# Idle matrix products as their own thread of TensorE's program order, and norms placed ahead of clears on VectorE, in a two-layer decoder on eight cores

## The diff under test

TensorE: the pair of idle products in front of each group is taken out; idle products become a thread "I" with one product a step, 57 of them, written into the bank of the next exponential scores once that bank has been read. All four order strings are new. VectorE: the constants `own` and `own4` are made before the presets of K, and the two clears come as three pieces each, each one a step of the preparation. The order string of VectorE now has the norm steps (A, B) after four preparation steps, instead of after seven.

```diff
--- before.py
+++ after.py
@@ -73,7 +73,7 @@
 PARTS_BEFORE = (None, 0, 3, 7)
 CTX_N = {1: 1, 3: 2}
 PREPARED = {of: i + 1 for i, of in enumerate(("idle", "V0", "tri", "ones", "V1", "identb", "V3", "select16", "first", "V2", "K2", "window", "ternary"))}
-DVE_PREPARED = {of: i + 1 for i, of in enumerate(("pair", "own_pair", "K1", "K3", "own", "select8"))}
+DVE_PREPARED = {of: i + 1 for i, of in enumerate(("pair", "own_pair", "own", "K1", "K3", "select8"))}
 
 
 K_LOADS = {1: 16 * 2 * PARTS, 3: 16 * PARTS}
@@ -88,23 +88,20 @@
 OWN_DVE, OWN_ACT = (0, 1), (2, 3)
 
 
-IDLE = 2
 ORDER = {
     "tensor":
-        "AAAKKAAKKAAAAAAAAAAAAABAAABAAAAXXXBXAXXXNXEXXEBEXBNXEEXEBBBBXEXENXVXEXEXNEXVXAEXEXEXEXEXNVVXXAEXAAEXEXNEAAAEEV"
-        "ENAEXAEAEVEEAANVEEAAEEAXXAXVXXNBEBNXEBEXXEVNBEEBNEEVVVABBAAABABAAAAXXBXXBXNXBBXEXEBXEXBENXEVXEEXXNEEXNEVNEXEEE"
-        "ANEEVVVVABBABBBBBBBXXAXXXXANXXEEAEENEEXEEVVBABABABEBNAABBBKBVBB",
+        "AAAKKAKKAAAAAAAAAAAAAAAAABAAAAAXXBXBXXXIXNXEEXBEXEIXBXNVXEKEBBXEXBENXBXEXEXENXEVXEXEXAEEXVVNXAEXAEAXEENXXAEAEA"
+        "ANVXEAEXAVEXAEAIEENAAEEAXEXAXEXVNXVXNXBEEXENEIBEVBNEVEEVIVBAIBIIABAIBIIIAIABAAIBAXIAXXBXBXXNBBEEXBXBXXEENXXEEV"
+        "ENEXXENEXXEENVEENVEEAVVVIBIIIABIBIIIIAIIBIBIBIBBIXXABXXXIXIXANXEEAENEIIEEEEVVBIIIBBIIXIIIBBIAIIVBAINIIAIEIIIIA"
+        "BBIIIBIBAB",
     "vector":
-        "PPPPPPPABABPPPPAAAPAKAKPAAAAAAAAPPAPPBAPAAXXXBXXXXNXBXXNXBXXXXXNXXXXNKXXXXKNXXXAXXAAXXNAAANAAXANAAAXXXAXNBXXNB"
-        "XBXNNBBABAABABBXXXXBBNXXXBXXXNBXXXNXXNNXNABBBBAAXXXXXXNKXXNNAAABXBBABBBAABBB",
+        "PPPPABABPPPAAAKPAPPKPAAPAAAAAAAPPPPAPPAPAPPPBAXXXXXXBNXBXXXXNBXXXXNXXXXNXXXKXXNAXXAXNAXXAANAAAXAXXANAAKXXAXXXN"
+        "XXNBXNNBBABABABABBXBXXXBBXNXBXXXXNBXKXNXXNXXNNABBBABAXXXXXXXNXNAAXBNBBABBABAABBB",
     "scalar":
-        "AAPAAAAKKPKAPKKKKKABAAAKBKAAKEBEEBEEBEPEEEBEEEEEEEAAEEAEEAEEEAEEEEAEAAEEAAEEAABEBEEEBEEEEBAAABAAPBBBABBEEEEBBE"
-        "EEEEEEEAKEEEEBABBBBBAAEEEEEEEEBABAEABBBBB",
+        "AAPAAAAKKKAKPPKKAKABKKAAKABAKEEBEEBEEEBEEEEPEBEEEEAEAEEAEEAEAEEAEAPAEEEAAEAEEAEBEEEEBEEEEABABAABABABBBBEBEBKEE"
+        "EEEEEEEEAEEEEBABBBBABAEEEEEEEEBBBBAABBABE",
     "gpsimd":
-        "PPPPABPPPPPPPPBPPKPPKKPPAABPNPPPANNPKPNPPPNPNPPPAPBPPNANPAPNNNBNKPPABAPNNPNNBNNPPBANPNPBAANABBBBAB",
+        "PPPPPABPPPPPPPPPPABKPPPKPPKKPAPNBPNNPBPNPAPPPPNNKPPPANANPPNANNNPBABNBANPNNPNNBABAPPNPNPPPAABBNBBAB",
 }
 
 
@@ -537,6 +534,17 @@
                     T_.transpose(bank(C[t]).bitcast(BF16)[:, 0:P], nm[:, q % 2, :], identb[:]).then_inc(sem("nm_turned"), 1)
                     yield
 
+            def idle_products():
+                pe.wait_ge(sem("prepared"), PREPARED["idle"])
+                for _ in range(ORDER["tensor"].count("I")):
+                    n = exp_units[0]
+                    pe.wait_ge(*((sem("probs_ready"), n - 1) if n >= 2 else (sem("first_probs"), 8)))
+                    mm(bank(EB[n % 2]), idle[:, 0:P], idle[:], start=True, stop=True)
+                    yield
+            exp_units = [0]
             def exponentials():
                 for n, (q, u) in enumerate(UNITS):
                     p, t, g = FOURS[q]
@@ -549,10 +557,6 @@
                         pe.wait_ge(sem("masks_ready"), 2)
                     dst = bank(EB[n % 2])
                     if u == 0:
-                        pe.wait_ge(sem("prepared"), PREPARED["idle"])
-                        for _ in range(IDLE):
-                            mm(dst, idle[:, 0:P], idle[:], start=True, stop=True)
 
                         pe.wait_ge(sem("q_shifted"), q + 1)
                     if p == 1:
@@ -567,6 +571,7 @@
                             ins = mm(dst[:, at:at + P], K[p][:, b, tile_of(kt)], Q[p][:, a, tile_of(t)],
                                      start=p == 3 and kt == 0, stop=True, skip_group_check=True)
                     ins.then_inc(sem("exp_scores"), 1)
+                    exp_units[0] = n + 1
                     yield
 
             def value_sums():
@@ -810,7 +815,7 @@
                 yield from layers(t)
 
             take_turns(ORDER["tensor"], {"A": tile(0), "B": tile(1), "K": context(), "X": maxima(), "N": turn_maxima(),
-                                         "E": exponentials(), "V": value_sums()})
+                                         "E": exponentials(), "V": value_sums(), "I": idle_products()})
 
         @block.scalar
         def _(act):
@@ -1159,6 +1164,10 @@
                 ins.then_inc(sem("dve_prepared"), 1)
                 V_.scalar_tensor_tensor(own_pair[:], own_low[:, 0:4:2], -1.0, own_high[:, 0:4:2], ALU.mult, ALU.subtract).then_inc(sem("dve_prepared"), 1)
                 yield
+                link(V_.tensor_reduce(own[:], ident[:].rearrange("p (h e) -> p h e", e=8), AX.X, ALU.add))
+                V_.tensor_reduce(own4[:], own[:].rearrange("p (r i) -> p i r", i=4), AX.X, ALU.add).then_inc(sem("dve_prepared"), 1)
+                yield
                 dve.wait_ge(sem("dve_prepared"), DVE_PREPARED["pair"])
                 for m in range(2):
                     ins = V_.tensor_copy(K[1][:, m:8:2, :].bitcast(F32), pair[:, 0, 2 * m, :].bitcast(F32).unsqueeze(1).to_broadcast([P, 4, SK // 2]))
@@ -1174,17 +1183,13 @@
                     else:
                         done(ins)
                     yield
-                link(V_.memset(sel_k8[:], 0.0))
-                yield
-                link(V_.memset(sel_q8[:], 0.0))
-                yield
-                dve.wait_ge(sem("ident_ready"), 1)
-                link(V_.tensor_reduce(own[:], ident[:].rearrange("p (h e) -> p h e", e=8), AX.X, ALU.add))
-                V_.tensor_reduce(own4[:], own[:].rearrange("p (r i) -> p i r", i=4), AX.X, ALU.add).then_inc(sem("dve_prepared"), 1)
-                yield
+                for sel_ in (sel_q8, sel_k8):
+                    for part in range(PARTS):
+                        done(V_.memset(sel_[:, part], 0.0))
+                        yield
 
                 ident8 = ident[:].rearrange("p (a d) -> p a d", d=8)
+                dve.wait_ge(steps.sem, steps.n)
                 for q_part, lo, hi, step in ((0, 0, 24, 3), (0, 24, 40, 2), (0, 40, 48, 1), (1, 1, 24, 3), (1, 25, 40, 2), (2, 2, 24, 3)):
                     done(V_.tensor_copy(sel_q8[:, q_part].rearrange("p a (r x) -> p (a r) x", r=2)[:, :, lo:hi:step], ident8))
                     yield
```

## What the kernel has to compute

```python
x = x + linear_attention(norm(x))              # 16 heads, causal, phi = elu + 1
x = x + cross_attention(norm(x), ctx, mask)    # 16 heads of 8, 512 keys
x = x + experts(norm(x))                       # top 2 of 8, gated
x = x + window_attention(norm(x))              # 16 heads of 8, causal, window 128
x = x + cross_block(norm(x), ctx)              # 8 heads of 16, softmax - lambda * softmax,
                                               # then ln1, relu ffn (512), ln2
x = x + ternary_ffn(norm(x))                   # rms norm, up to 512, gelu, rms norm, down
```

## The kernel as it stood

| | |
|---|---|
| Time, median of 3 runs | 183.32 us |
| Profiled execution's own time | 183.25 us |
| Its span, slowest core (core 1) | 181.5 us |
| Spans of all cores | 177.2 to 181.5 us |
| Mean granted TensorE clock, cores | 0.877 to 0.910 |
| TensorE matmul busy | 139.3 us (77%) |
| VectorE busy | 111.7 us (62%) |
| ScalarE busy | 74.4 us (41%) |
| GpSimd busy | 69.5 us (38%) |
| Chain that ended last | PE 57%, DVE 19%, issue 11%, POOL 8%, ACT 3% |

### One profiled run, no edit

One profiled execution on the slowest core, in us unless ns is written; L12 is line 12 of the kernel. 1 busy time (PEld: TensorE's weight loads), 2 busy tenths in 40 slices (PEclk: granted clock), 3 DMA queues, 4 the chain that ended last, 5 costly groups with the idle time before them and its releaser, 6 DMA issues.

```text
span 181.5 us, 4022 instructions; the slowest of 8 cores (177.2 to 181.5 us)
## 1 busy us (share of the span) xinstructions
PE 139.3 (77%) x1433; PEld 95.6 (53%) x1433; DVE 111.7 (62%) x350; ACT 74.4 (41%) x163; POOL 69.5 (38%) x195
## 2 busy tenths in 40 slices
PE   0069995676999998999998397999954898586282
PEld 0047452443766755568754274876733576385181
DVE  6856597258977779753769759964323775532511
ACT  3046641413755535458543123675611356611010
POOL 6093830008285488073363133263701164020301
PEclk9999999559999999999999859999995699975555
DMA  5998253000018000000000000000000000000000
GB/s 122 194 270 280 82 146 114 0 0 2 4 43 161 4 5 0 4 0 4 0 4 0 2 0 2 4 0 5 0 4 0 0 0 4 0 0 0 2 18 14
DMA packets 3940, 6.77 MB, mean 37 GB/s; under 512 B 1032, under 2 KB 2960, under 8 KB 3728
## 3 DMA queue, kind: packets, MB, share of 16 engines
q1 hardware_dynamic: 3488, 6.04, 12.2%
q10 hardware_dynamic: 432, 0.46, 1.7%
HBM read 5.59 MB, written 0.92 MB: 36 GB/s over the span
## 4 chain that ended last, share of the span: by engine, by line
PE 57%; DVE 19%; issue 11%; POOL 8%; ACT 3%; POOLq 1%; DVEq 0%; ACTq 0%
PE ps L627 8%; PE ps L590 7%; PE ps L567 6%; PE ps L517 6%; PE ps L555 4%; DVE mx L1033 3%; PE ps L559 3%; POOL roots L324 3%; PE ps L684 2%; PE ps L758 2%; PE ps L617 2%; PE ps L470 2%; PE ps L703 2%; PE ps L485 2%; DVE stats L974 1%
## 5 line engine op out<-in xcount | busy, mean ns | idle before, releaser
L875 ACT ACTIVATE probs<-ps 128x512 f32<-128x512 f32 (+1 forms) x64 | 34.7, 571 | 21.9 <-PE ps L567 21.4
L324 POOL TENSOR_TENSOR roots<-mv,power 128x1 f32<-128x1 f32 x14 | 7.9, 565 | 59.7 <-DVE mv L976 59.6
L517 PE MATMUL ps<-K,Q 128*128 128x512 bf16 (+2 forms) x80 | 24.4, 353 | 3.9 <-DVE mx L1033 2.0
L1031 DVE CUSTOM_DVE_ANT_0 junk<-ps,maskq_add 128x512 bf16<-128x512 f32 x32 | 21.4, 689 | 5.5 <-PE ps L517 5.4
L567 PE MATMUL ps<-Q,K 128*128 128x128 bf16 x240 | 23.1, 219 | 0.6 <-ACT probs L875 0.5
L567 PEld LDWEIGHTS ps<-Q,K 128*128 128x128 bf16 x240 | 18.1, 98 | 9.2 <-ACT probs L875 0.9
L1033 DVE TENSOR_REDUCE mx<-ps 128x1 f32<-128x512 f32 (+2 forms) x32 | 18.9, 619 | 6.4 <-PE ps L517 6.2
L470 PE MATMUL ps<-ident,hn 128*128 128x128 f32 x10 | 3.8, 384 | 18.1 <-DVE hn L986 18.0
L826 ACT COPY hT<-ps 128x128 f32<-128x128 f32 x14 | 3.7, 265 | 32.4 <-PE ps L470 32.4
L590 PE MATMUL ps<-probs,V 128*32 128x128 f32 x480 | 16.0, 275 | 0.0
L450 POOL CAST nm<-mx 128x4 bf16<-128x4 f32 x20 | 3.9, 193 | 28.8 <-DVE mx L1033 15.2
(11 more groups left out here) (204 smaller groups left out, 286.0 us busy)
## 6 DMA issues: line engine op xcount, KB each, us to landing
W<-weights_dram SPq DMA_DIRECT2D x2, 512.0 KB, 11.5
W<-weights_dram SPq DMA_DIRECT2D x1, 896.0 KB, 11.0
k_store<-ctx_parts SPq DMA_DIRECT2D x6, 128.0 KB
rows<-rows_dram SPq DMA_DIRECT2D x1, 516.5 KB, 10.9
K<-k_store SPq DMA_DIRECT2D x2, 192.0 KB
K<-k_store SPq DMA_DIRECT2D x3, 128.0 KB, 5.9
K<-k_store SPq DMA_DIRECT2D x1, 384.0 KB, 4.8
cT<-ctxT_dram ACTq DMA_DIRECT2D x1, 256.0 KB, 3.1
```

Of the source, the lines that this page charges most:

```text
L324: G.tensor_tensor(roots[:, t, 0:1], mv[:, t, 2:3], power[:, 0:1], ALU.pow).then_inc(sem(f"root_ready{t}"), 1)
L517: ins = mm(dst[:, i * keys:(i + 1) * keys], Q[p][:, a, tile_of(t)], K[p][:, b, 0:keys], start=p != 2, stop=True, skip_group_check=True)
L875: A.activation(probs[:, n % PROBS, 0:width_of(n)], bank(EB[n % 2])[:, 0:width_of(n)], ACT.Exp, scale=SCALE[FOURS[q][0]]).then_inc(sem("pro ...
L1031: ins = V_.tensor_tensor_reduce(junk[:, n % 2, :], b, maskq_add[:, t, :], 1.0, NEG_EXP, ALU.add, ALU.max, to)
```

## Expected

TensorE, nearly always busy from 44 to 150 us, carries the chain; in thin stretches it waits for norms and runs partly at low clock. 183.3 - 2 - 2 - 2 - 3.5 = 173.8, said as 174.5 us for friction; range 169 to 180.5.

## Measured

Change in run time: -5.9%.

The changed kernel takes 171.84 us (median of 4 runs, 171.22 to 173.24), the kernel before 183.29 us beside it: a ratio of 0.941, 95% interval 0.932 to 0.951. The profiled execution took 171.99 us, its slowest core (core 3) spans 170.2 us, and the cores lie between 167.8 and 170.2 us. Their mean granted clock is 0.953 to 0.967, where it was 0.877 to 0.910. In some executions a few cores or a whole die run at a lower granted clock (one of the kernel before took 195.84 us, with four cores at 0.77 to 0.78), and the times and ratios here leave such executions out except where all of them are named.

The account below looks back on a forecast made before the run.

Parts of the forecast that it names:

- Start: Start of the chain: the two whole clears go behind the first norms, two small reductions come ahead; about 2 us saved.
- the condition that the forecast named: At the start: the saving of about 2 us holds unless the first weights land too late.
- Dense stretches: Dense TensorE work: some 20 of 40 idle products leave places where they delayed real work, about half felt; 2 us saved.
- only 2 of the new products stand before the twentieth score group: Dense stretches: of 57 new idle products only 2 come before the twentieth score group, most of them in thin stretches.
- Thin stretches: At 100 to 110 us and near 140 us: idle products hold the clock; 2 us saved together, after the fillers' cost.
- The clock mechanism: Thin stretches and tail: idle products fill TensorE's waits, so real work runs at full instead of low clock.
- the way to a slower kernel that the forecast named: Thin stretches and tail: fillers fail to hold the clock, some 15 land on the chain; 187 us, slower 0.11.
- Tail: After 160 us: full clock gives 6 us less; after fillers ahead of ready work and unfilled gaps, 3.5 us counted.
- the first tile's square sums: Tail: these sums, 1.50 us between the second tile's layers, now stand in a gap, counted as an additional gain.

## Afterwards

### Why the prediction was right, and where it was not

The prediction, 174.5 us with a range of 169 to 180.5 us, named four sources: an earlier start, fewer idle products in the dense stretches, a clock held in the two thin stretches (in which few scores are ready), and one held in the tail. The kernel took 171.84 us, from 183.3 us. The main cause is where the idle products stand. With all else of the change kept and the old pairs in front of each group of scores, the kernel took 184.15 us; with no idle product 178.86 us; with the 34 new ones ahead of the tail 174.88 us; with the 23 of the tail as well 171.84 us. So 7.0 of the 11.5 us come from the new fillers, through TensorE's clock. Of the rest, leaving out the pairs in the old order gives 0.8 us, and the new start and the new order of the real work together 3.5 us (182.38 to 178.86 us, both kernels without any idle product). The new start alone, on the old kernel, gave 2.7 us in the five shorter of ten executions and 1.2 us over all ten. The new order was not run by itself.

The total came out better than its parts. The forecast gave 2, 2, 2 and 3.5 us to start, dense stretches, thin stretches and tail; by the medians of the cores these became 3.5, 4.5, 1.7 and 1.6 us shorter. Two misses upwards and one downwards partly cancel, and that is luck.

**Start: forecast 2 us, measured 3.5 us to the first maxima.** The mechanism was right: the norms no longer stand behind the two clears. The sum counted only the clears (1.34 and 1.35 us) and missed that the presets of K for the last attention block, 0.66 us on the same chain, and 0.6 us of idle time beside the clears also went. The chain behind the norms was not as unbroken as the forecast took it to be: with the new start alone the second `hn`, the last step of the norms, ended 3.7 to 4.1 us earlier and the first maxima came 3.4 us earlier. And the condition that the forecast named, weights that land too late, came true on two of eight cores of that kernel (first maxima at 45.4 and 46.0 us instead of 40.1 to 40.6), but on no core of the changed one.

**Dense stretches: forecast 2 us, measured 4.5 us.** The forecast took some 20 of the 40 old idle products as leaving places where they delayed real work, and half of that as felt. The two things it left out are the order around them and what happens behind. Taken out of the old order alone, the pairs made the dense stretches 1.9 us shorter, but the kernel only 0.8 us: between the 13th and the 18th transposed maxima TensorE was busy all of 16.4 us with them and 14.9 of 16.0 us without, so their places became waits there, and the tail lost its clock on five cores instead of one (24.3 us for 22.1 by the medians). Put back into the new order, the pairs cost 5.3 us of the kernel's time, 3.1 and 2.4 us in the dense stretches. So the 4.5 us are a gain of order and pairs together. The statement that only 2 of the new products stand before the twentieth score group was misread: 2 stand before the twentieth single unit of exponential scores, and 34 before the twentieth group.

**Thin stretches: forecast 2 us, measured 1.7 us against the kernel before, and 4.0 us for the fillers in the new order.** The clock mechanism was right, the rest not. Without fillers the new order is slower in the second thin stretch than the old one (19.8 us at a clock of 0.69 to 0.73, against 17.9 us at 0.81); the fillers bring the clock to 1.00 and the stretch to 17.0 us. The forecast also took both stretches as one kind. In the first the clock was held on five cores (16.9 us) and lost on three (19.1 us), the slowest core among them: there the window from 100 to 110 us has the clock of before, 0.66. Without any filler this stretch takes 18.0 to 18.3 us in the same order, so fillers that do not hold the clock cost those three cores about 0.9 us: the way to a slower kernel that the forecast named, real, but only here.

**Tail: forecast 3.5 us, measured 1.6 us by the medians, 4.9 us from slowest core to slowest core.** The clock mechanism was right: the 23 fillers are worth 3.0 us of the kernel's time, and eight products on the chain took 2.09 us without them and 1.16 or 0.98 us with them. The size was not. The forecast read the tail of the one core of the kernel before whose clock was lowest there (24.7 us at 0.63; the median was 22.1 us). It also counted as a further gain that the first tile's square sums (1.50 us) leave the chain. They do, but without fillers the tail in the new order took 23.2 us, 1.1 us more than before, at a clock of 0.67 to 0.74 instead of 0.73 to 0.79 (one core 0.63), so this gain does not show by itself. The count of fillers was too low as well: the forecast spoke of 32 for the thin stretches and the tail together, and the order has 11 and 17 in the thin stretches and 23 in the tail.

The Trainium skill, on the page TensorE: Matmul & The Clock Gate, section "Part 1: The HAM clock gate", says that "the default state is throttled, and activity releases the throttle". The runs here agree: the tail's 23 products, whose results nobody reads, take the clock of the tail from 0.74 to 1.00 on the slowest cores.

### What to carry to other kernels

A product that keeps the clock up is worth its place only where real work after it would run at the low clock: look for stretches with a granted clock near 0.5 to 0.8 and put the fillers into the waits there, and take them out of stretches that have 1.00 anyway. Then see whether the clock was held on every core: where it was not, the fillers cost about 0.9 us of an 18 us stretch here. What an instruction costs on the chain is not what its removal gives back: 40 products of 0.215 us were worth 0.8 us in one order and 5.3 us in another, so try the removal in the order in which it will stand, and look at the stretches behind it too, whose clock can change. Read the clock of every core; the slowest is often the one whose clock fell, and its tail is not the median's.

### What the runs showed of the hardware

**The same instructions, the same waits, and another clock.** Around 100 us cores 0 and 3 of the changed kernel do the same work, 0.78 us apart. Core 0, then core 3 (window, length, PE busy, PEld, DVE, ACT, POOL, clock):

```profile
95.00:98.00 3.00, 2.06 (x8) 0.65 (x6) 2.61 (x12) 0.40 (x2) 0.55 (x1) 1.00 0.01 3
98.00:101.00 3.00, 2.01 (x16) 1.12 (x16) 2.47 (x9) 1.07 (x3) 0.00 (x0) 1.00 0.00 0
101.00:104.00 3.00, 2.49 (x20) 1.69 (x22) 2.77 (x9) 0.75 (x2) 0.55 (x1) 1.00 0.00 0
```

```profile
96.00:99.00 3.00, 1.98 (x9) 0.73 (x7) 2.51 (x11) 0.62 (x2) 0.55 (x1) 1.00 0.01 3
99.00:102.00 3.00, 2.68 (x16) 1.41 (x15) 2.63 (x9) 0.28 (x3) 0.00 (x0) 0.66 0.00 0
102.00:105.00 3.00, 2.33 (x15) 1.71 (x16) 1.42 (x5) 0.57 (x1) 0.55 (x1) 0.50 0.00 0
```

In the first window TensorE was busy 1.98 of 3.00 us on core 3 and 2.06 on core 0; then the clock went to its lower level (0.50, 1.2 GHz) on core 3 and stayed at the upper one (1.00, 2.4 GHz) on core 0. The fall costs 2.2 us of this stretch (19.1 for 16.9 us), on cores 3, 5 and 7. Cores 0, 1, 2 and 6 lost the clock for a while in the tail instead, which is 21.2 to 21.3 us there for 19.7 to 19.8 us on the other four; core 4 lost it in the first dense stretch (49.9 us for 48.5). So behind the first maxima and up to the last write of X every core lost it once, each group at another place. The Trainium skill, TensorE: Matmul & The Clock Gate, section "Part 1: The HAM clock gate", says that the window in which the gate watches the engine "doesn't reset when your kernel starts". That would explain how equal programs part here; no run of this case tests it.

**A norm's last step and GpSimd's clears at the same time.** In the changed kernel the second `hn` took 2.06 us on seven cores and 0.66 us on core 4; in the kernel with the new start alone, 0.35 us. Core 3, then core 4 (start us, us, engine, line, operation):

```profile
7.13 2.06 DVE L991 TENSOR_SCALAR hn<-X,mv,roots 128x128 f32<-128x128 f32 x1 [0.33 <-POOL roots L321]
...
7.18 1.93 POOL L305 MEMSET V<- 128x512 f32 x4
```

```profile
7.03 0.66 DVE L991 TENSOR_SCALAR hn<-X,mv,roots 128x128 f32<-128x128 f32 x1 [0.32 <-POOL roots L321]
7.08 2.54 POOL L305 MEMSET V<- 128x512 f32 x4
```

On core 3 `hn` ends at 9.19 us, just behind the four clears of V (9.11 us); on core 4 it ends at 7.69 us and the clears take 2.54 us instead of 1.93 us. In the kernel with the new start alone the clears of V begin behind `hn` (7.24 us, after 6.73 us on core 0). That the clears hold `hn` up is read from this overlap; no run moved the clears alone. The Trainium skill, SBUF — State Buffer, section "Who interferes with whom", says that VectorE in a two-port mode and GpSimd share a pair of ports, and that whoever issues first holds it while the other is blocked. The trace agrees in that one of the two waits, and which one differs by core. It does not show who issued first: on both cores `hn` is recorded 0.05 us ahead of the clears. The wait cost little: the first transposed maxima come at 40.3 us (median) in this kernel and at 40.4 us with the new start alone, where `hn` was not held.
